# One-hot sums of graph attention: seven full-width products a chunk, or four column groups and a placement product

**Profiler page.** The page is one execution under the profiler, slowest core; times in us unless marked ns, Lnnn a source line. Parts: engine busy times, 40 slices in busy tenths (PEclk is TensorE's granted clock), DMA queues, the critical chain, the costliest instruction groups (busy, mean ns, idle before and its releaser), DMA issues. The chain is left out here.

```text
span 3698.6 us, 42516 instructions
## 1 busy us (share of the span) xinstructions
PE 2828.5 (76%) x12268; PEld 1635.3 (44%) x12268; DVE 1558.8 (42%) x5471; ACT 1030.1 (28%) x2518; POOL 2668.4 (72%) x2800
## 2 busy tenths in 40 slices
PE   6689999866766667888888677888977677777774
PEld 4577777655555543343333333333433233333332
DVE  5378876644544451232232312332323223534434
ACT  4466666644445430111111201111211100001000
POOL 2577777777777767777777757777777577777775
PEclk9689888988888888898998888998988888888875
DMA  6799999755555537666666456666664566666653
GB/s 191 213 286 302 305 304 292 200 157 157 157 157 155 156 86 225 200 201 198 199 205 185 118 179 197 203 200 201 203 196 129 160 200 208 209 206 212 207 164 100
DMA packets 444988, 723.54 MB, mean 196 GB/s; under 512 B 115843, under 2 KB 272020, under 8 KB 444753
## 3 DMA queue, kind: packets, MB, share of 16 engines
q0 software_dynamic: 130480, 353.90, 33.9%
q1 hardware_dynamic: 313888, 366.87, 31.4%
q10 hardware_dynamic: 384, 0.00, 0.0%
HBM read 625.47 MB, written 95.00 MB: 195 GB/s over the span
## 5 line engine op out<-in xcount | busy, mean ns | idle before, releaser
L1147 POOL DMA_INDIRECT ring<-message_table,src_index x1785 | 1695.5, 950 | 601.9 <-issue 562.7
L1212 PE MATMUL ps<-ring,attention_work 128*128 128x512 f32 x1764 | 955.0, 682 | 27.7 <-DMA attention_work<-message_table 23.9
L559 POOL DMA_INDIRECT ring<-attention_table,src_index x784 | 756.3, 965 | 253.0 <-issue 236.8
L1282 PE MATMUL ps<-ring,attention_work 128*32 128x256 f32 x3570 | 328.1, 439 | 488.3 <-DMA ring<-message_table,src_index 480.7
L1212 PEld LDWEIGHTS ps<-ring,attention_work 128*128 128x128 f32 x1764 | 366.3, 218 | 435.2 <-issue 400.6
L1704 PE MATMUL ps<-ring,one_hot 128*128 128x265 f32 x1568 | 524.2, 451 | 27.0 <-issue 25.7
L1370 DVE SCALAR_TENSOR_TENSOR block_o<-ps,inv_deg,root 128x256 f32<-128x256 f32 x147 | 71.1, 484 | 827.7 <-PE ps L1250 827.7
L1437 ACT ACTIVATE ring<-ps 128x256 f32<-128x256 f32 (+1 forms) x225 | 86.1, 383 | 1106.9 <-PE ps L1282 1106.8
L1282 PEld LDWEIGHTS ps<-ring,attention_work 128*32 128x32 f32 x3570 | 76.2, 114 | 708.5 <-DMA ring<-message_table,src_index 479.9
L1704 PEld LDWEIGHTS ps<-ring,one_hot 128*128 128x128 f32 x1568 | 307.3, 216 | 88.1 <-issue 56.0
L1352 DVE TENSOR_TENSOR attention_work<-attention_work,ps 128x160 f32<-128x160 f32 (+2 forms) x261 | 73.3, 293 | 492.9 <-PE ps L1224 492.8
(11 more groups left out here) (167 smaller groups left out, 3151.1 us busy)
## 6 DMA issues: line engine op xcount, KB each, us to landing
ring<-dense_adjacency SPq DMA_DIRECT2D x441, 256.0 KB
attention_work<-message_table SPq DMA_DIRECT2D x441, 128.0 KB
attention_work<-in_dst_edges SPq DMA_DIRECT2D x112, 448.0 KB
dense_adjacency<-root SPq DMA_DIRECT2D x49, 768.0 KB
ring<-message_table,src_index POOLq DMA_INDIRECT x1785
attention_sums<-sums_out SPq DMA_DIRECT2D x112, 132.5 KB, 3.2
ring<-attention_table,src_index POOLq DMA_INDIRECT x784
message_table<-attention_work SPq DMA_DIRECT2D x98, 128.0 KB, 1.9
```

The lines of the kernel that those rows point to most:

```text
L559: pool.indirect_dma_start(m.ring[:, k, t, 0:cols], None, table, bass.IndirectOffsetOnAxis(ap=m.src[:, at:at + 1], axis=0)).then_inc(s[f"ro ...
L1147: pool.indirect_dma_start(m.quad_ring[:, k, j, :], None, m.tables[w.l], bass.IndirectOffsetOnAxis(ap=m.src[:, t:t + 1], axis=0)).then_inc( ...
L1212: last = nc.tensor.matmul(m.ps[:, 2 + half, :], m.m_rows[:, k, half * P:(half + 1) * P], m.a_rows[:, k, :], start=(j == 0), stop=(j == BLO ...
L1282: last = nc.tensor.matmul(m.ps[j * LANE:(j + 1) * LANE, 6 + u % 2, 0:D], m.lane_hot[:, u % 2, j * DEPTH + r, :], m.quad_ring[:, v % QUADS, ...
```

**Timings so far.**

| | before |
|---|---|
| time, median of 3 runs | 3705.34 us (3699.2 to 3706.86) |
| the profiled execution's own time | 3700.59 us |
| its span | 3698.6 us |
| busy PE / DVE / ACT / POOL | 2828.5 / 1558.8 / 1030.1 / 2668.4 us |
| first gather of attention starts | 117.5 us |
| last gather of attention starts | 1327.5 us |
| last cell scatter starts | 1373.4 us |
| last ScalarE pass of attention starts | 1381.43 us |
| first gather of the next stage starts | 1388.60 us |

**Reference program.**

```python
feat_src = (feat @ W_n).reshape(N, H, D)          # N = 6250, H = 8 heads, D = 32
...
e = (left + right + em_e) / 3.0
e = jnp.where(e > 0, e, NEG_SLOPE * e)
e_max = jax.ops.segment_max(e, dst, num_segments=N)
e_exp = jnp.exp(e - e_max[dst])
e_sum = jax.ops.segment_sum(e_exp, dst, num_segments=N)
a = e_exp / e_sum[dst]
msg = feat_src[src] * a[:, :, None]
rst = jax.ops.segment_sum(msg, dst, num_segments=N)   # E = 100000 edges into N nodes
```

**Change tried.** Edges of two neighbouring tiles (a lane) are taken to lie within 32 nodes, counted from the lane's first node. VectorE builds one-hots of 128 edges by 32 nodes for the seven tiles in one instruction. TensorE multiplies each with its tile's rows into the 32 PSUM partitions of its lane: four column groups, two tiles deep (one in the last). ScalarE copies the four lanes' sums to SBUF. VectorE builds a 128 by 128 matrix that says which node of the window each lane row belongs to, and one more product places the lane sums in the window, before the carried window is added as before. The order of TensorE's work in a step is new, the blocks of nodes come one step later, and the preparation loads the lanes' first nodes and adds a test that each lane spans fewer than 32 nodes. The diff, cut to its core:

```diff
@@ -264,6 +263,9 @@
                 load_rows(g)
             sp.dma_start(m.pair_dram.rearrange("(n o) -> n o", o=1),
                          bass.AP(tensor=edge_dst.tensor, offset=edge_dst.offset + FIRST_TILE * P, ap=[[DEPTH * P, PAIRS], [1, 1]]), allow_slow_non_contiguous=True).then_inc(s["pairs"], 16)
+            sp.dma_start(m.lane_dram.rearrange("(c j) -> c j", j=LANES)[:, :, None],
+                         bass.AP(tensor=edge_dst.tensor, offset=edge_dst.offset, ap=[[CHUNK, CHUNKS], [DEPTH * P, LANES], [1, 1]]),
+                         allow_slow_non_contiguous=True).then_inc(s["pairs"], 16)
             sp.wait_ge(s["no_run"].sem, 1)
             load_list(m.first[:, 1:CHUNKS], a["chunk_first"][:, 1:CHUNKS])
             load_list(m.first_all[:, 1:CHUNKS], a["chunk_first"][:, 1:CHUNKS].to_broadcast([P, CHUNKS - 1]))
...
@@ -276,7 +278,8 @@
             load_list(m.lin_c[0:P - 1], edge_dst[RUN:RUN + (P - 1) * LINE].rearrange("(q j) -> q j", j=LINE))
             load_list(m.lin_c[P - 1:P, 0:REAL - RUN], edge_dst[(P - 1) * LINE + RUN:E].rearrange("(o j) -> o j", o=1))
             load_list(m.src[:], a["src"])
-            sp.wait_ge(s["pairs"], 16)
+            sp.wait_ge(s["pairs"], 32)
+            load_list(m.lane_first, m.lane_dram[None, :].to_broadcast([P, CHUNKS * LANES]))
             load_list(m.pair_first, m.pair_dram[None, :].to_broadcast([P, PAIRS]))
             load_rows(6)
 
...
@@ -389,9 +392,13 @@
                     nc.vector.tensor_tensor(m.shift_by[:, 1:CHUNKS], m.first_f[:, 1:CHUNKS], m.first_f[:, 0:CHUNKS - 1],
                                             ALU.subtract).then_inc(conv, 1)
                 elif piece == 2:
-                    nc.vector.tensor_tensor(m.dst_rel[:].rearrange("p (c t) -> p c t", t=TILES),
-                                            m.dst.rearrange("p (c t) -> p c t", t=TILES),
-                                            m.first_f[:, :, None].to_broadcast([P, CHUNKS, TILES]), ALU.subtract)
+                    for r in range(DEPTH):
+                        lanes = (TILES - r + DEPTH - 1) // DEPTH
+                        last = nc.vector.tensor_tensor(m.dst_rel[:].rearrange("p (c t) -> p c t", t=TILES)[:, :, r::DEPTH],
+                                                       m.dst.rearrange("p (c t) -> p c t", t=TILES)[:, :, r::DEPTH],
+                                                       m.lane_first.rearrange("p (c j) -> p c j", j=LANES)[:, :, 0:lanes], ALU.subtract)
+                    last.then_inc(s["lanes"].sem, 1)
+                    nc.vector.tensor_scalar(m.below, m.first_f, -1.0, m.iota_p[:, 0:1], ALU.mult, ALU.add).then_inc(s["lanes"].sem, 1)
                 elif piece == 3:
                     nc.vector.tensor_tensor(m.place, m.dst, m.place, ALU.subtract).then_inc(conv, 1)
                 elif piece == 4:
...
@@ -405,6 +412,12 @@
                     nc.vector.scalar_tensor_tensor(m.odd_at, m.place, float(DEPTH * PITCH + 2 * MARGIN), m.odd_low, ALU.is_ge, ALU.add)
                     nc.vector.tensor_scalar(m.odd_pair, m.pair, float(LANE), None, ALU.is_ge)
                 elif piece == 6:
+                    dve.wait_ge(s["lanes"].sem, 2)
+                    nc.vector.tensor_scalar(m.odd_lane, m.dst_rel[:], float(LANE), None, ALU.is_ge)
+                    for j in range(LANES):
+                        rows = slice(j * LANE, (j + 1) * LANE)
+                        nc.vector.scalar_tensor_tensor(m.lane_in[rows, :], m.lane_first.rearrange("p (c j) -> p c j", j=LANES)[rows, :, j],
+                                                       float(-j * LANE), m.below[rows, :], ALU.add, ALU.add)
                     for j in range(LANES):
                         chunks = (PAIRS - j + LANES - 1) // LANES
                         rows = slice(j * LANE, (j + 1) * LANE)
...
@@ -1517,10 +1530,10 @@
     slot_at = {}
     for n in range(BLOCKS - 2):
         g, q = divmod(n + 2, GROUP)
-        slot_at[SUPER * g + STARTS[q] + 3] = n
-    slot_at[CHUNKS + 1], slot_at[CHUNKS + 2] = BLOCKS - 2, BLOCKS - 1
-    assert len(slot_at) == BLOCKS and max(slot_at) == CHUNKS + 2
-    steps = CHUNKS + 7
+        slot_at[SUPER * g + STARTS[q] + 4] = n
+    slot_at[CHUNKS + 2], slot_at[CHUNKS + 3] = BLOCKS - 2, BLOCKS - 1
+    assert len(slot_at) == BLOCKS and max(slot_at) == CHUNKS + 3
+    steps = CHUNKS + 8
 
     def at_step(c, later):
 
...
@@ -1693,29 +1706,33 @@
                 pe.wait_ge(s["bwd"].sem, s["bwd"].done(c))
                 nc.tensor.transpose(m.ps[:, 1, 512 - cols:512], m.seg_max, m.ident[0:cols, 0:cols]).then_inc(s["mt"].sem, 1)
 
-            def sum_tiles(c, tiles):
+            def lane_sums(c):
+
                 parity, k = c % 2, c % RING
-                if tiles[0] == 0:
-                    pe.wait_ge(s["denoms"].sem, s["denoms"].done(c))
-                    pe.wait_ge(s["weighed"].sem, s["weighed"].done(c))
-                    pe.wait_ge(s["onehot"].sem, s["onehot"].done(c))
-                    pe.wait_ge(s["kept"].sem, s["kept"].free(c))
-                for t in tiles:
-                    last = nc.tensor.matmul(m.ps[:, 6 + parity, 0:SUMC], m.one_hot[:, parity, t, :], m.ring[:, k, t, 0:SUMC],
-                                            start=(t == 0), stop=(c == 0 and t == TILES - 1))
-                if tiles[-1] < TILES - 1:
-                    return
+                pe.wait_ge(s["denoms"].sem, s["denoms"].done(c))
+                pe.wait_ge(s["weighed"].sem, s["weighed"].done(c))
+                pe.wait_ge(s["onehot"].sem, s["onehot"].done(c))
+                pe.wait_ge(s["kept"].sem, s["kept"].free(c))
+                for r in range(DEPTH):
+                    for t in range(r, TILES, DEPTH):
+                        j = t // DEPTH
+                        last = nc.tensor.matmul(m.ps[j * LANE:(j + 1) * LANE, 6 + parity, 0:SUMC], m.one_hot[:, parity, t, :],
+                                                m.ring[:, k, t, 0:SUMC], start=(r == 0), stop=(r == DEPTH - 1 or t + 1 == TILES))
+                last.then_inc(s["summed"].sem, 1)
+
+            def window_sums(c):
+
+                parity = c % 2
+                pe.wait_ge(s["copied"].sem, s["copied"].done(c))
+                pe.wait_ge(s["placed"].sem, s["placed"].done(c))
                 if c:
-
                     pe.wait_ge(s["kept"].sem, s["kept"].done(c - 1))
                     pe.wait_ge(s["shifted"].sem, s["shifted"].done(c - 1))
+                last = nc.tensor.matmul(m.ps[:, 6 + parity, 0:SUMC], m.place_mat[:, parity, :], m.lane_out[:, parity, :], start=True, stop=(c == 0))
+                if c:
                     last = nc.tensor.matmul(m.ps[:, 6 + parity, 0:SUMC], m.shift_mat[:, parity, :], m.sums_out[:, 1 - parity, :],
                                             start=False, stop=True)
-                last.then_inc(s["summed"].sem, 1)
-
-            def sum_tile(c, t):
-                if 0 <= c < CHUNKS:
-                    sum_tiles(c, range(t, t + 1))
+                last.then_inc(s["windowed"].sem, 1)
 
             def turn(n):
                 pe.wait_ge(s["h"].sem, s["h"].done(n))
@@ -1734,26 +1751,20 @@
 
             for c in range(-4, steps):
                 if 0 <= c - 2 < CHUNKS:
-                    sum_tiles(c - 2, range(HELD, TILES))
+                    lane_sums(c - 2)
+                if 0 <= c + 1 < CHUNKS:
+                    to_heads(c + 1)
                 if 0 <= c + 3 < CHUNKS:
                     kinds_of(c + 3)
-                kind_tiles(c + 3, range(0, 4))
-                if 0 <= c + 1 < CHUNKS:
-                    to_heads(c + 1)
+                kind_tiles(c + 3, range(TILES))
+                if 0 <= c + 3 < CHUNKS:
+                    left_of(c + 3)
+                for n in at_step(c, 3):
+                    project(n)
                 if 0 <= c < CHUNKS:
                     to_edges(c)
-                sum_tile(c - 1, 0)
-                kind_tiles(c + 3, range(4, 5))
-                sum_tile(c - 1, 1)
-                kind_tiles(c + 3, range(5, 6))
-                sum_tile(c - 1, 2)
-                kind_tiles(c + 3, range(6, TILES))
-                if 0 <= c + 3 < CHUNKS:
-                    left_of(c + 3)
-                sum_tile(c - 1, 3)
-                sum_tile(c - 1, 4)
-                for n in at_step(c, 3):
-                    project(n)
+                if 0 <= c - 2 < CHUNKS:
+                    window_sums(c - 2)
                 for n in at_step(c, 2):
                     turn(n)
 
@@ -1805,9 +1816,25 @@
             def shifting(c):
 
                 if c >= 2:
-                    dve.wait_ge(s["summed"].sem, s["summed"].done(c - 2))
+                    dve.wait_ge(s["windowed"].sem, s["windowed"].done(c - 2))
                 nc.vector.tensor_scalar(m.shift_mat[:, c % 2, :], m.step_att, m.shift_by[:, c:c + 1], None,
                                         ALU.is_equal).then_inc(s["shifted"].sem, 1)
+
+            def placing(c):
+
+                if c >= 2:
```

(72 more changed lines are left out.)

**Effect.** Run time stayed within half a per cent, up by 0.5%.

The changed kernel takes 3720.87 us (median of 8 runs, 3715.93 to 3725.64) against 3701.8 us of the kernel before on the same chip (8 runs): ratio 1.005, 95% interval 1.0039 to 1.0061, so 0.5% or 19 us slower. On a second chip it was 1.004 (1.0027 to 1.0054). The forecast was 3702 us, no change.

A forecast was written before the change was run, and what follows sets the result against it. GpSimd, issuing indirect DMAs one after the other, was taken to pace attention. Ring waits saved 9 us, less 2 for preparation and 4 for later blocks: 3 us less, 3702 us, with 3688 to 3716 eight times in ten.

The forecast's parts named there:

- the 8.9 us of ring waits: Attention stage: GpSimd's waits for TensorE's last sum product to free a ring slot; all 8.9 us were to go.
- GpSimd paces the stage: Attention stage: GpSimd issues 784 row gathers (965 ns) and 197 cell scatters (989 ns) one after the other, 1248 us.
- What TensorE sheds: Attention sums: column groups save about 2.5 us a chunk, placement adds 0.45; 2 us a chunk, 230 us in all, mostly idle.
- What VectorE gains: Attention chunks: two small comparisons add about 0.6 us a chunk to VectorE, off GpSimd's path.
- The rival with VectorE: Edge counting: VectorE lacks slack, 0.6 us on some 45 chunks costs 27 us, 3732 us; slower by over 0.2%: 0.21.
- The preparation: Before the attention stage: one more small load and some VectorE passes cost about 2 us.
- The later blocks: End of attention: the last two node blocks run a step later, behind GpSimd's last scatter, costing about 4 us.

**Why the prediction was wrong.**

The forecast was 3702 us, no measurable change; the kernel became 0.5% (19 us, on another chip 0.4%) slower.

**The main cause** is the new order of TensorE's work together with the two builds that VectorE got. The new order puts the head transposes, which wait for VectorE's scan (running maxima of the scores) of the same step, ahead of work that waits for nothing, and the transpose back to edges, which VectorE's next step needs first, at the step's end. With the old order alone put back the changed kernel took 3712.9 us, 0.13% over the kernel before (interval 0.02 to 0.23%); with VectorE's two builds alone left out for all but two chunks, 3712.9 us, 0.15% over (0.06 to 0.24%); with both, 3715.2 us, 0.12% over (0.03 to 0.21%). The changed kernel itself is 0.50% over, and 0.40% on another chip. So each is worth 0.25 to 0.37 points of the ratio, 9 to 14 us, and together they are worth no more. The kernel with both undone ran beside the changed kernel on one chip, 3715.2 against 3728.0 us; those with one undone ran on a chip where only the kernel before stood beside them.

How it reaches the end is shown only in part. Moved into the kernel before, the new order alone cost 0.53%: VectorE then waited 81.5 us for the transposes back at 300 to 660 us (none before), TensorE 42.1 us for the scan (1.1 before), and GpSimd's waits for a ring slot rose from 8.9 to 32.7 us. In the changed kernel the mutual waits are there too (41.3 and 56.3 us), but its ring waits were 11.1 us in one trace and 6.9 us in another. They do not follow the time: 11.8 us with the old order, 15.8 us with the builds left out (mutual waits still 51.3 and 54.7 us), 3.8 us with both. That TensorE and VectorE form one loop, which either remedy takes under GpSimd's pace, fits the times, which do not add up, but is argued and not shown.

**The step that failed** is the sentence that the 8.9 us of ring waits go, "since a slot is freed no later and TensorE gets slack"; with it the new order of TensorE's work was put at nothing, without a reason, and VectorE's builds were held to be off GpSimd's path. TensorE did get less work (2828.5 to 2741.2 us busy), but a slot is freed when TensorE's turn comes, and its turn waited for VectorE: the ring waits were 11.1 us, and order and builds cost 9 to 14 us where 9 were to be gained. The 8.9 us were read as a fixed leftover of a stage paced by GpSimd alone. In the kernel before, small changes raised them: node blocks and window stores one step later to 20.4 us (0.49% slower), the preparation alone to 16.5 us (0.21%), the new order to 32.7 us (0.53%). As the preparation alone changes nothing in this stage, a rise of that size can also be a difference between executions or chips.

**GpSimd paces the stage**: right. 784 gathers stayed at 968 ns (965 before) and 197 scatters at 993 ns (989); after 660 us the two traces drift only 1.2 us further apart over the remaining gathers.

**What TensorE sheds**: near in size, by two errors that cancel. The forecast took seven records of 451 ns for a chunk's sums, 3.2 us; a product of fp32 has two records, and the sums were 4.68 us a chunk. They fell to 1.37 us for 14 records, so the price of 0.09 us was right for a record and half of a product's. The placement costs 0.96 us instead of 0.45. That is 2.35 us less a chunk, where 2 were forecast. TensorE's busy time fell by 87 us only. From 100 to 1400 us the times of all its groups add up to 207.6 us less (1220.8 to 1013.2 us): the sums and the placement are 264 us less, the other products 56 us dearer, with a granted clock of 0.75 instead of 0.85. The busy time counts overlapping groups once, and the interleaved groups of the kernel before overlapped by 230 us, those of the changed kernel by 109 us.

**The clock**: a lower mean clock does not by itself make the loss, since with the old order it was 0.79 at 300 to 500 us and the kernel lost 0.13% only. In a single stall it has its part: after TensorE had stood for 6.8 us, the products of the next step took 10.4 us instead of 6.0 us, and GpSimd then waited 4.9 us. The Trainium skill, "TensorE: Matmul & The Clock Gate", section "What's actually happening", has the array at 1.2 GHz when idle and 2.4 GHz when busy; the trace agrees, with the same 14 records (one chunk's products 128 by 32) at 1.65 us and, after an idle time of 6.8 us, at 3.04 us.

**What VectorE gains**: the size held (0.31 and 0.20 us from start to start, against 0.6 forecast), its weight did not. The rival with VectorE, no slack left between its waits, gave 27 us; leaving the builds out brought 9 to 13 us back.

**The preparation**: 2 us forecast, 3.1 us measured in the trace. VectorE is on the path there: the lanes' places in four pieces take 1.42 us, the test 0.54, the difference in two parts and one more pass 0.4 more, the final reduction over 784 more columns 4.38 instead of 3.56. The traces with this preparation began the gathers anywhere from 120.6 to 126.7 us, those without it from 117.0 to 120.2 us, and with it alone the kernel before was 0.21% (8 us) slower. It can account for the 4 us that stayed when order and builds were undone; no run took it out of the changed kernel.

**The later blocks**: 4 us behind the last scatter forecast. In the changed trace it is 3.0 us, but six other traces with the later blocks, one of them of the changed kernel on another chip, have 59.9 to 61.7 us there against 61.1 before; so the later step as such costs nothing there. Elsewhere it cost 0.49% in the kernel before, and no more than its share of 0.12% in the changed kernel with order and builds undone.

**What stays open.** The traces of the kernels with only the order or only the builds undone show gathers of 1217 us and as many ring waits as the changed kernel's; their gain stands in the medians of 9 and 11 runs. With both undone the gathers took 1207.1 instead of 1217.5 us, but 3.1 us of this are ring waits and the rest is the length of the gathers and scatters themselves, whose cause no run shows. Single traces of different chips differ by more than these effects: the stage of the layers, the same in all kernels, took 2310 us in the first two and 2315 to 2318 us in the four from the last chip. The share of the later step in the changed kernel was not measured.

**What to carry to other kernels.**

When one engine paces a stage and others are near 90% busy, ask of each small wait of the pacing engine what stands behind it: the 8.9 us of 3700 here were 16 to 33 us in the traces of three variants that added almost no work. Work taken from an engine helps only if its instruction order keeps independent work between a dependent instruction and what it waits for; here less work for TensorE in a worse order was slower. Try a new order and a later stage alone in the old kernel: each cost about as much as the whole change lost. And judge effects of 0.3% by medians on one chip: the single traces here differ by as much for other reasons.

**What the hardware showed that was not expected.**

With work taken from TensorE its granted clock was lower (0.90 to 0.78 at 300 to 500 us, 0.86 to 0.75 at 700 to 900 us), and products that were not changed took longer, the kinds (128 by 32) 291 instead of 264 ns a record. Of the 371 us that the sums gave up, the placement took 107, dearer products 56, and 121 had been hidden under other groups; 87 us show in TensorE's total.

Records in four column groups of 32 overlap on fp32 rows of 265 columns: 14 records of 387 to 411 ns each ended within 1.09 us.
